# GpSimd's output-bias additions and convolution-weight split, moved behind the q, k, v products

### What does this kernel compute?

```python
qkv = einsum('bhwc,cd->bhwd', ln(x), w_qkv)        # q, k, v
k = softmax(k, axis=-2)
context = einsum('bdwc,bpwc->bdpc', v, k)
out = einsum('bhec,bhnc->benc', context, q)
x = x + einsum('bhwc,cd->bhwd', out, w_out) + b_out   # the bias b_out
t = x + moe_top2(ln(x))            # 8 experts, 128 -> 512 -> 128, silu
x = t + grouped_conv3x3(ln(t)) + bias  # its weights are split in a high and a low part
x = x + moe_top1(ln(x))            # 8 experts, gelu
```

### What was edited?

The two bias additions, each one instruction over a half of `X` (128 x 2048), become four instructions each (128 x 512) and wait for more: the first four for all q, k, v products, the second four for the contexts of half 0. The two instructions that split the convolution weights come behind them. VectorE waits for each piece instead of for each half.

```diff
             def add_bias(s, bias, stage):
                 wait_all_normal(pool, stage, s)
-                pool.tensor_tensor(X[:, s, :, :], X[:, s, :, :], bias[:, None, :].to_broadcast([P, NT, P]), ALU.add).then_inc(biased, 1)
+                for g in range(4):
+                    xs = X[:, s, 4 * g:4 * g + 4, :]
+                    pool.tensor_tensor(xs, xs, bias[:, None, :].to_broadcast([P, 4, P]), ALU.add).then_inc(biased, 1)
...
+            pool.wait_ge(attn_loaded, 48)
+            pool.wait_ge(qkv_done, NT * HALVES)
+            add_bias(0, bout_bc, "attn")
+            pool.wait_ge(gram_done, HEADS)
+            add_bias(1, bout_bc, "attn")
+
             pool.tensor_copy(conv_hi[:, :, :], conv_w[:, :, :]).then_inc(split_ready, 1)
             pool.wait_ge(split_ready, 2)
             pool.tensor_tensor(conv_lo[:, :, :], conv_w[:, :, :], conv_hi[:, :, :].bitcast(F32), ALU.subtract).then_inc(split_ready, 1)
-            pool.wait_ge(attn_loaded, 48)
-            for s in range(HALVES):
-                add_bias(s, bout_bc, "attn")
             number(0)
...
             def add_projected(s, g):
-                if g == 0:
-                    v.wait_ge(biased, s + 1)
+                v.wait_ge(biased, 4 * s + g + 1)
                 v.wait_ge(proj_done, 4 * s + g + 1)
```

### Where does the old version spend its time?

The page is one execution under the profiler, slowest core; times in us unless marked ns, Lnnn a source line. Parts: engine busy times, 40 slices in busy tenths (PEclk is TensorE's granted clock), DMA queues, the critical chain, the costliest instruction groups (busy, mean ns, idle before and its releaser), DMA issues.

```text
span 570.3 us, 11068 instructions
## 1 busy us (share of the span) xinstructions
PE 437.7 (77%) x2935; PEld 375.5 (66%) x2935; DVE 284.5 (50%) x1054; ACT 289.3 (51%) x714; POOL 248.3 (44%) x257
## 2 busy tenths in 40 slices
PE   3599999364999999999910669677794398989891
PEld 2257669364999999999910447555674287877781
DVE  6987446886244444444405344544248244445440
ACT  3375665941666676666611121611227177767660
POOL 2630000065444444544347777700003357777752
PEclk9889999655899999999975798867896599999996
DMA  6900000030222222222212111681025522222220
GB/s 181 292 0 2 0 1 2 1 149 9 53 67 65 68 69 66 65 64 66 56 41 56 52 51 52 129 259 41 0 58 102 106 58 76 68 74 68 73 55 1
DMA packets 46397, 38.47 MB, mean 67 GB/s; under 512 B 7085, under 2 KB 41146, under 8 KB 46112
## 3 DMA queue, kind: packets, MB, share of 16 engines
q1 hardware_dynamic: 38928, 21.94, 14.0%
q0 software_dynamic: 7440, 16.19, 11.5%
HBM read 24.99 MB, written 13.57 MB: 68 GB/s over the span
## 4 chain that ended last, share of the span: by engine, by line
PE 51%; DVE 15%; DMA 14%; issue 8%; POOL 6%; ACT 3%; POOLq 1%; DVEq 0%; SPq 0%; ACTq 0%
PE bank L735 12%; PE bank L705 11%; PE bank L726 11%; DMA xg<-rows,src 10%; PE bank L585 4%; PE bank L719 3%; PE bank L629 3%; POOL ws L510 2%; POOL result L542 2%; DMA rows<-xd 2%; PE bank L597 2%; DVE stats L1081 1%; PE bank L642 1%; ACT xd L869 1%; POOL xpad_lo L526 1%
## 5 line engine op out<-in xcount | busy, mean ns | idle before, releaser
L535 POOL DMA_INDIRECT xg<-rows,src x110 | 108.5, 987 | 96.3 <-PE bank L719 47.5
L735 PE MATMUL bank<-ws,hidden 128*128 128x128 f32 x880 | 121.5, 282 | 0.0
L726 PE MATMUL bank<-xgT,hidden 128*128 128x128 f32 x880 | 119.9, 281 | 0.2 <-ACT hidden L975 0.2
L726 PEld LDWEIGHTS bank<-xgT,hidden 128*128 128x128 f32 x880 | 110.5, 197 | 0.7 <-issue 0.7
L735 PEld LDWEIGHTS bank<-ws,hidden 128*128 128x128 f32 x880 | 107.1, 192 | 3.3
L526 POOL TENSOR_TENSOR xpad_lo<-xpad_lo,signed_id 128x576 fp32r<-128x576 f32 (+1 forms) x12 | 20.3, 1692 | 145.3 <-DVE xpad_lo L1207 145.3
L510 POOL DMA_INDIRECT ws<-by_slot,pos_i x64 | 61.4, 959 | 29.1 <-issue 19.2
L975 ACT ACTIVATE hidden<-w 128x512 f32 x110 | 70.1, 637 | 5.0 <-issue 3.3
L1374 DVE TENSOR_SCALAR y<-bank,wt 128x128 f32<-128x128 f32 x71 | 24.9, 351 | 81.3 <-PE bank L735 80.3
L965 ACT ACTIVATE hidden<-bank 128x512 f32<-128x512 f32 x71 | 42.4, 597 | 43.9 <-PE bank L726 43.9
L960 ACT ACTIVATE hidden<-bank,b_cols 128x128 f32<-128x128 f32 x156 | 44.4, 368 | 29.7 <-PE bank L726 27.9
(11 more groups left out here) (167 smaller groups left out, 669.0 us busy)
## 6 DMA issues: line engine op xcount, KB each, us to landing
w<-in_L_ffn_W SPq DMA_DIRECT2D x16, 512.0 KB, 6.0
by_slot<-y SPq DMA_DIRECT2D x71, 64.0 KB
rows<-xd SPq DMA_DIRECT2D x4, 1040.0 KB, 6.9
X<-in_x SPq DMA_DIRECT2D x8, 256.0 KB, 6.0
rows<-X SPq DMA_DIRECT2D x2, 1024.0 KB, 8.3
xg<-rows,src POOLq DMA_INDIRECT x110
ws<-by_slot,pos_i POOLq DMA_INDIRECT x64, 2.5
result<-y,to POOLq DMA_INDIRECT x39, 2.3
```

Of the source, the lines that this page charges most:

```text
L535: pool.indirect_dma_start(out=xg[t.u][:, 0:ROWS[l]], out_offset=None, in_=rows[l], in_offset=bass.IndirectOffsetOnAxis(ap=src[t.u][:, 0:1] ...
L726: ins = pe.matmul(to_, w1_tile[t.r][:, k * P:(k + 1) * P], xgT[t.r][:, :], start=True, stop=True)
L735: ins = pe.matmul(p_y[t.r][:, 0:P], hT[t.r][:, k * P:(k + 1) * P], w2_tile[t.r][:, k, :], start=(k == 0 and not l), stop=(k == FC - 1))
```

### What were the times without the change?

| what | us |
|---|---|
| median of three executions | 575.43 |
| profiled execution, its own time | 572.08 |
| its span | 570.3 |
| busy: TensorE / VectorE / ScalarE / GpSimd | 437.7 / 284.5 / 289.3 / 248.3 |
| share of VectorE in the chain that ended last | 15% |
| the last q, k, v products (four) end, on TensorE | 52.17 |
| the context products of half 0 end; the output products begin | 55.40 |
| VectorE masks the second four contexts of half 0 | 56.14 to 56.82 |
| VectorE's first addition of a projected output begins | 66.80 |
| GpSimd's split of the convolution weights: copy and subtraction | 1.14 and 2.61 |
| granted TensorE clock, 28 to 33 us and 33 to 100 us | 0.62 and 1.00 |

### Faster or slower?

Faster: a run takes 1.1% less time than it did.

| | kernel before | kernel after |
|---|---|---|
| median of ten executions, us | 576.29 | 569.97 |
| ratio to before, 95% interval | | 0.9892, 0.987 to 0.9914 |
| median of a second comparison, us | 577.24 | 568.41 |
| its ratio, 95% interval | | 0.9838, 0.9794 to 0.9883 |
| profiled execution, us, and its span | 572.08, 570.3 | 563.97, 562.1 |

The change makes the kernel 6.3 us faster in the first comparison and 8.8 us in the second, on another occasion.

What follows compares the result with a forecast made beforehand. The prediction took VectorE, held up by GpSimd, to bound the kernel between 19 and 26 us. From 575.4 us it took 7.7 for waits and 0.7 for the clock, added 0.4 of cost: 567.4 us, range 564.5 to 570.5.

Steps and rivals of the forecast that it cites:

- The waits: Two variance additions of half 1 and the maximum at 37.10 us stop waiting for GpSimd: 2.1 + 4.3 + 1.3 = 7.7 us back.
- That the waits lie on the path: The 7.7 us from the three VectorE instructions is on the chain, as everything behind it shifts.
- The clock: TensorE's granted clock of 0.62 from 28 to 33 us, after its idle time, goes away: another 0.7 us gained.
- Which instruction would meet a piece: At the new place only one two-input VectorE instruction, the maximum of half 1, waits, at most a piece, about 1 us.
- Its cost: Bias pieces at the new place delay the maximum of half 1, mostly absorbed by the masking behind it: 0.4 us added.
- The slack before the mask: Behind the maximum of half 1, the output product needing the mask comes about 2 us later, so masking mostly absorbs the wait.
- The rival that GpSimd would not let VectorE in between pieces: Maximum of half 1 and masking wait for remaining additions and split, some 9.3 us: 577.0 us; no separate chance given.
- The time: Whole kernel: 567.4 us, range 564.5 to 570.5; chances 0.92 faster, 0.06 the same, 0.02 slower.

### Why was the prediction right, and which step of it missed?

The main cause: GpSimd's additions and its split no longer hold VectorE. Two tiny instructions of the variances and one of the maxima, which read two inputs from SBUF, took 2.30, 4.48 and 1.45 us before and take 0.17 to 0.18 us after, 7.70 us less. With GpSimd additions to a buffer that nothing reads put back in the old places, and the weight split with them, the three took 1.38, 3.94 and 0.92 us again, and the time came back to 0.998 of the kernel before (0.994 to 1.0021). So it is the running of GpSimd's instructions at that moment, not the data in `X` nor the finer waits.

Point by point:

- **The waits, forecast 7.7 us.** Measured 7.70. Each of the three ended within 0.06 us of the end of a GpSimd instruction. The page SBUF — State Buffer of the Trainium skill, in Who interferes with whom, states that a VectorE instruction with two SBUF inputs contends with a GpSimd instruction that reads SBUF, not with one that only writes it. The trace agrees: with GpSimd fills of an unread buffer, which only write, running in the old places, the three took 0.17 to 0.19 us.
- **That the waits lie on the path.** Right: the stretch from the first of these instructions to the first projected addition fell from 47.85 to 39.22 us. With the split alone put back, a wait longer by 1.23 us made the stretch longer by 1.23 us.
- **The clock, estimated at 0.7 us.** The stretch fell by 8.63 us, 0.93 more than the three instructions did. From 28 to 33 us the granted clock is 1.00, where it was 0.62 behind TensorE's idle time, and the last twelve products of q, k, v of half 0 take 4.54 us instead of 6.20. That is 1.66 us less, more than the 0.93, so not all of it was on the path.
- **Which instruction would meet a piece: the step that missed.** The prediction said that only two-input instructions wait, that copies and statistics do not, and that the maximum of half 1 would wait for a piece. That maximum took 0.18 us; the one-input scaling behind it, from SBUF to SBUF, took 1.20 us, to the end of a piece. That the maximum did not wait as well was not foreseen and is luck for the sum: it began 0.15 us before the end of the piece ahead. Beside the fills such scalings took 1.36, 2.27 (four of them) and 0.87 us instead of 0.17, 1.11 and 0.17. The copies that the forecast had seen running freely read PSUM. The page SBUF — State Buffer of the Trainium skill states in the same section, Who interferes with whom, that `copy`, `cast` and `tensor_scalar` can enter two-port modes, and that VectorE in such a mode contends with GpSimd. The trace agrees for `tensor_scalar`: 1.36 us beside a fill, 1.20 beside an addition.
- **Its cost, forecast 0.4 us.** It was about 0: from the end of the contexts to the first projected addition it took 66.80 - 55.40 = 11.40 us before and 57.95 - 46.54 = 11.41 after. The slack before the mask was not 2 us but some 1.2, of which 1.06 were used. The later output products also wait until VectorE has scaled the first ones, which it does behind the mask; with whole additions at the new place TensorE stood idle for 3.60 us until that scaling. So the cost was nothing by a small margin.
- **The rival that GpSimd would not let VectorE in between pieces.** It did not come true: the wait was one piece. The danger behind it was real, though. With whole additions at the new place, the scaling took 4.44 us, 3.91 us reached the first projected addition, and the ratio was 0.9911.
- **The time.** 569.97 us lies in the range (564.5 to 570.5), near its upper end; 567.4 was forecast. The terms of the sum come to a gain of 8.0 us. The stretch gained 8.63, but the whole time only 6.3 us in the first comparison, and 8.8 in a second (ratios 0.9892 and 0.9838). The 8.63 us, 1.5%, lie in the second interval and just outside the first. Behind the first projected addition the first profiled executions took 503.5 us before and 504.2 after, so there nearly all of the gain reached the end; a second profiled execution of the kernel after took 508.8. Of its additional 4.6 us, 3.5 are in the convolution's products: the same nine products took 2.58 us at a granted clock of 1.00 in the first and 4.21 us at 0.50 in the second. That the first comparison fell short by such differences of the clock alone is likely but not shown. With the weight split alone put back, too, the whole time gained less (3.6 us, interval 1.7 to 5.5) than the stretch (7.40).

### What carries over to other kernels?

An instruction of a few elements that took microseconds was waiting here, though the profile counts it as busy: compare such a one with its own kind elsewhere, and look for a GpSimd instruction with the same end. Work of GpSimd that has time belongs where VectorE is not on the path; where it must run beside VectorE, short pieces bound each wait, and one-input scalings within SBUF have to be counted among those that wait, while reductions and statistics did not wait here. Moving only one of two such instructions can merely change which VectorE instruction meets the other.

### What did the runs show of the hardware that was not expected?

- A GpSimd instruction that only writes SBUF left two-input VectorE instructions alone (0.17 to 0.19 us) but held one-input scalings within SBUF (1.36 us instead of 0.17 for 128 x 16). A reciprocal of the same shape was not held (0.25 us).
- A waiting VectorE instruction got in between two GpSimd instructions that stood back to back, and the next VectorE instruction then waited for the whole second one (they took 1.00 and then 4.44 us, with whole additions).
- The granted clock in the convolution differed between executions of one kernel (1.00 and 0.50 in the same nine products): 3.5 us in TensorE's busy time there (67.4 and 70.9), of 4.6 us between the first projected addition and the end (504.2 and 508.8 us).
